# A decoder layer pair in float32: the shift row and the ones row at partition 32 of each stack half, written by the engines

### What does this kernel compute?

```python
q = q / math.sqrt(D)                                   # D = 16, H = 16, t = 4096
scores = jnp.einsum('bhqd,bhkd->bhqk', q, k)
scores = jnp.where(causal[None, None], scores, -jnp.inf)
attn = jax.nn.softmax(scores, axis=-1)
out = jnp.einsum('bhqk,bhkd->bhqd', attn, v)
```

### What was edited?

The spare row of each half moves from partition 48 to partition 32, between the second and the third copy, where an engine can write it. VectorE computes the shift as one number, and ScalarE, VectorE and GpSimd write the rows from it: the first chunk's shift rows by ScalarE and VectorE, all ones rows and the later chunks' shift rows by GpSimd. The transfers of these rows are gone from the bounded path. Each load of a head's 48 rows becomes two transfers, of 32 and of 16 rows. The tensor engine waits for the rows of a chunk beside the chunk's loads.

```diff
+AT_ROW = 2 * D
...
-        BLOCK = QUAD * 16
+        BLOCK = 2 * QUAD * 16
...
-        def shift_rows(eng, s):
-
-            eng.wait_ge(row_ok, 1)
+        def row_of(stack, half, n):
+
+            first, end = CHUNKS[n]
+            return stack[half + AT_ROW:half + AT_ROW + 1, first * GW:end * GW].rearrange("o (g t) -> o g t", t=P)
+
+        def ones_for(n):
+
+            first, end = CHUNKS[n]
+            return k["ones"][0:1, :].unsqueeze(1).to_broadcast([1, (end - first) * GT, P])
...
         def bounded_scalar(act):
-            shift_rows(nc.scalar, 0)
+            act.wait_ge(value_ok, 1)
+            for half in HALVES:
+                nc.scalar.activation(row_of(qs[1], half, 0), ones_for(0), ACT.Copy, scale=value[:, :]).then_inc(early_row, 1)
...
+            for half in HALVES:
+                v.tensor_scalar(row_of(qs[0], half, 0), ones_for(0), value[:, :], None, ALU.mult).then_inc(early_row, 1)
             for r in range(2):
                 v.memset(psO[r][:, :], 0.0).then_inc(zeroed, 1)
...
                     pe.wait_ge(chunk_in[chunk_of(qb)], 2 * BLOCK * (1 + g * (end - first)))
+                    if g == 0:
+                        pe.wait_ge(ones_row, 4 * (chunk_of(qb) + 1))
+                    if g == 0 and qb:
+                        pe.wait_ge(late_row, 4 * chunk_of(qb))
...
-            pe.wait_ge(ones_in, ONES)
-            pe.wait_ge(rows_in, 4 * 16)
+            pe.wait_ge(early_row, 4)
...
         def bounded_gpsimd(pool_eng):
-            pass
+            for n in range(1, len(CHUNKS)):
+                one_rows(n)
+                for s in range(NSTK):
+                    for half in HALVES:
+                        nc.gpsimd.tensor_scalar(row_of(qs[s], half, n), ones_for(n), value[:, :], None, ALU.mult).then_inc(late_row, 1)
+            pool_eng.wait_ge(late_row, 4 * (len(CHUNKS) - 1))
+
+        def one_rows(n):
+
+            for s in range(NSTK):
+                for half in HALVES:
+                    nc.gpsimd.tensor_copy(row_of(ks[s], half, n), ones_for(n)).then_inc(ones_row, 1)
...
                 h, half = QUAD * g + c, HALVES[c % 2]
-                sp.dma_start((qs, ks)[w][c // 2][half:half + SROWS, t0:t1].bitcast(F32),
-                             stacks[w][:, h * D:(h + 1) * D, t0:t1]).then_inc(sem, 16)
+                for n, end, at in ((0, 2, half), (2, COPIES, half + AT_ROW + 1)):
+                    sp.dma_start((qs, ks)[w][c // 2][at:at + (end - n) * D, t0:t1].bitcast(F32),
+                                 stacks[w][n:end, h * D:(h + 1) * D, t0:t1]).then_inc(sem, 16)
...
                 load_columns(sp, 0, 0, *CHUNKS[0], chunk_in[0])
-                one_rows(sp, 1)
-                shift_rows(sp, 1)
...
                 nc.gpsimd.memset(one_row[:, :], 1.0).then_inc(clear, 1)
+                one_rows(0)
...
                 load_columns(act, 1, 0, *CHUNKS[0], chunk_in[0])
-                one_rows(nc.scalar, 0)
...
-                v.tensor_scalar(shift_row[:, :].rearrange("o (g t) -> o g t", t=P),
-                                k["ones"][0:1, :].unsqueeze(1).to_broadcast([1, GT, P]), product[:, :], -SLACK,
-                                ALU.mult, ALU.mult).then_inc(row_ok, 1)
+                v.tensor_scalar(value[:, :], product[:, :], -SLACK, None, ALU.mult).then_inc(value_ok, 1)
+                dve.wait_ge(value_ok, 1)
```

More of the change, by code:

```diff
@@ L502, in attend @@
         one_row = pool.sb("one_row", [2, GW])
-        shift_row = pool.sb("shift_row", [1, GW], F32R)
+        value = pool.sb("value", [1, 1])
         vs = [pool.sb(f"vs{u}", [P, NT, 32]) for u in range(2)]
@@ L530, in attend @@
             pool.sem(n) for n in ("longest_ok", "lengths_ok", "both_ok", "rest_ok", "product_ok", "bound_ok"))
-        row_ok, rows_in, ones_in = (pool.sem(n) for n in ("row_ok", "rows_in", "ones_in"))
+        value_ok, early_row, late_row, ones_row, ones_in = (
+            pool.sem(n) for n in ("value_ok", "early_row", "late_row", "ones_row", "ones_in"))
         chunk_in = [pool.sem(f"chunk_in{n}") for n in range(len(CHUNKS))]
@@ L543, in attend @@
         CLEARED = 1
-        ONES = len(HALVES) * NSTK * 16
+        ONES = NSTK * 16
         CHAIN = 2
@@ L741, in general_sync @@
                 sp.wait_ge(chunk_in[n], 2 * BLOCK)
-            sp.wait_ge(rows_in, len(HALVES) * 16)
+            sp.wait_ge(clear, CLEARED)
+            sp.wait_ge(ones_row, 4)
+            load(sp, 0, 0)
+            for s in range(NSTK):
+                rows = ks[s][SROWS:MROWS, :].rearrange("o (g t) -> o g t", t=GW)
+                sp.dma_start(rows.bitcast(F32), one_row[:, :].unsqueeze(1).to_broadcast([2, G, GW])).then_inc(ones_in, 16)
             store_shift(0, uses(FIRST, "T"))
@@ L756, in general_gpsimd @@
             g = nc.gpsimd
+            pool_eng.wait_ge(ones_row, 4)
             for u in range(2):
@@ L865, in run @@
                         if fresh:
-                            if h >= 0:
-                                pe.wait_ge(stack_in[s], STACK * (h + 1 + s) // 2)
+                            pe.wait_ge(stack_in[s], STACK * ((h + 1) // 2 + 1))
                             fresh = False
@@ L914, in general_tensor @@
             pe.wait_ge(ones_in, ONES)
-            for n in range(len(CHUNKS)):
-                pe.wait_ge(chunk_in[n], 2 * BLOCK)
             run(FIRST, -1, -1, NSTK - 1, 0, 0)
```

### What does the profiler show before the change?

The page is one execution under the profiler, slowest core; times in us unless marked ns, Lnnn a source line. Parts: engine busy times, 40 slices in busy tenths (PEclk is TensorE's granted clock), DMA queues, the critical chain, the costliest instruction groups (busy, mean ns, idle before and its releaser), DMA issues. The chain is left out here.

```text
span 2548.1 us, 36566 instructions
## 1 busy us (share of the span) xinstructions
PE 2264.7 (89%) x14607; PEld 1289.2 (51%) x14607; DVE 1053.4 (41%) x1955; ACT 1529.0 (60%) x2134; POOL 617.7 (24%) x524
## 2 busy tenths in 40 slices
PE   8779999999999999988786689997798999649998
PEld 4423223322332332338674578886354555429997
DVE  4421002100210120106566545653677777456664
ACT  4469999999999999974322244553222222115554
POOL 0000000000000000000334356764244334343543
PEclk9879999999999999998897889998898999869999
DMA  6611011001100100013001046663100000133442
GB/s 245 242 79 43 7 38 44 13 8 45 38 13 10 52 9 1 1 59 105 24 23 66 19 127 159 150 163 44 61 17 17 34 17 17 57 108 75 120 120 29
DMA packets 115921, 159.27 MB, mean 63 GB/s; under 512 B 16320, under 2 KB 78272, under 8 KB 115360
## 3 DMA queue, kind: packets, MB, share of 16 engines
q1 hardware_dynamic: 95504, 128.00, 14.7%
q0 software_dynamic: 19968, 27.96, 6.3%
q10 hardware_dynamic: 272, 0.88, 0.1%
HBM read 98.79 MB, written 57.57 MB: 61 GB/s over the span
## 5 line engine op out<-in xcount | busy, mean ns | idle before, releaser
L599 ACT ACTIVATE att_ring<-att_scores 128x1024 f32<-128x1024 f32 (+1 forms) x1088 | 975.8, 1229 | 28.3 <-PE att_scores L658 27.7
L677 PE MATMUL att_psO<-att_ring,values_vall 128*17 128x512 f32 (+3 forms) x4608 | 561.6, 565 | 0.4 <-ACT att_ring L599 0.4
L658 PE MATMUL att_scores<-att_qs,att_ks 49*128 49x512 f32 (+3 forms) x2304 | 483.5, 467 | 29.5 <-DMA att_qs<-att_shift_row 28.9
L658 PEld LDWEIGHTS att_scores<-att_qs,att_ks 49*128 49x128 f32 x2304 | 207.5, 185 | 567.2 <-ACT att_ring L599 517.6
L609 DVE TENSOR_TENSOR att_ring<-att_ring,const_tri 128x512 f32<-128x512 f32 x128 | 88.5, 692 | 821.3 <-ACT att_ring L599 817.0
L1078 POOL COPY out_os<-first_o 128x1024 f32<-128x1024 f32 x8 | 8.2, 1036 | 1049.3 <-POOLq L928 1021.0
L677 PEld LDWEIGHTS att_psO<-att_ring,values_vall 128*17 128x17 f32 x4608 | 79.9, 95 | 139.5 <-issue 117.4
L2071 POOL TENSOR_TENSOR lin_spread<-lin_qsT,const_head 128x1024 f32<-128x1024 f32 x64 | 120.2, 1900 | 71.9 <-issue 36.8
L2383 PE MATMUL lin_psA<-lin_spread,lin_kexp 128*128 128x512 f32 x256 | 133.3, 649 | 4.6 <-POOL lin_spread L2071 1.2
L1845 POOL DMA_INDIRECT acc_dram<-rt_y,rt_to x64 | 110.7, 1730 | 79.7 <-DVE rt_y L1924 65.1
L46 PE MATMUL moe_psY<-moe_w,moe_hid 128*128 128x256 f32 x960 | 125.8, 286 | 2.4 <-DVE moe_hid L2791 2.4
(11 more groups left out here) (354 smaller groups left out, 3135.1 us busy)
## 6 DMA issues: line engine op xcount, KB each, us to landing
experts_w<-L_ffn_w SPq DMA_DIRECT2D x16, 1024.0 KB, 7.0
qstack_dram<-first_o SPq DMA_DIRECT2D x24, 512.0 KB, 4.6
kstack_dram<-first_o SPq DMA_DIRECT2D x24, 512.0 KB, 5.1
att_qs<-qstack_dram SPq DMA_DIRECT2D x96, 96.0 KB
att_ks<-kstack_dram SPq DMA_DIRECT2D x96, 96.0 KB
first_o<-L_ffn_Wg SPq DMA_DIRECT2D x16, 512.0 KB, 3.8
first_o<-L_ffn_Wu SPq DMA_DIRECT2D x16, 512.0 KB, 4.8
first_o<-L_ffn_Wd SPq DMA_DIRECT2D x16, 512.0 KB, 6.2
```

The source lines that it names most:

```text
L599: nc.scalar.activation(dst, src, ACT.Exp).then_inc(p_ok, 1)
L658: ins = t.matmul(scores[step % BUFS][:, c % 2, at:at + width(i)], ks[c // 2][half:half + SROWS + 1, kt * P:(kt + 1) * P], qs[c // 2][half: ...
L677: ins = t.matmul(psO[b % 2][32 * c:32 * c + D + 1, GW - w:], vall[:, kt, QUAD * g + c, :], slot(i)[:, place_of(i, c):place_of(i, c) + w], ...
```

### How fast was the old version?

| | |
|---|---|
| time, median of 3 (lowest to highest) | 2549.37 us (2548.92 to 2549.48) |
| the profiled execution | 2549.9 us |
| its span | 2548.1 us |
| TensorE busy | 2264.7 us (89%) |
| ScalarE busy | 1529.0 us (60%) |
| VectorE busy | 1053.4 us (41%) |
| GpSimd busy | 617.7 us (24%) |

### What happened to the run time?

The kernel needs nearly the same time, 0.37% more.

| | before | after |
|---|---|---|
| time, median (lowest to highest) | 2549.04 us (2547.64 to 2549.48), 7 runs | 2558.14 us (2555.68 to 2559.53), 7 runs |
| ratio | | 1.0037, 95% interval 1.0028 to 1.0047 |
| span of the profiled execution | 2548.1 us | 2556.1 us |
| loads issued to first scores | 112.76 to 142.19 us: 29.4 | 111.46 to 141.63 us: 30.2 |
| second chunk's first scores | 162.66 us | 167.67 us |

What follows compares the result with a forecast made beforehand. The prediction took the start of attention, waiting for loads on three DMA engines, to bound the kernel. A gain of 4 us less 0.5 us at the second chunk gave 2546.0 us, between 2542 and 2551.

Steps and rivals of the forecast that it cites:

- Attention's start waits for loads that run on three DMA engines: At attention's start: first scores wait 28.86 us for transfers, with three of sixteen DMA engines busy at some 26 GB/s each.
- Without the row transfers and with the cut, the scores start near 138 us, 4 us earlier: At attention's start: first scores can begin near 138 us instead of 142.19, a gain of 4 us.
- The cut costs the busiest engine one row more for each first load, at the 26 GB/s of before: In the first chunk's loads: the busiest engine brings 17 rows instead of 16 per load, 557 kB in 21.4 us.
- The second chunk lands when it is due, 0 to 1 us late: At the second chunk's first scores: due and loaded at about 158.5 us, so 0 to 1 us becomes new wait.
- GpSimd's late rows are in time: In attention's later chunks: GpSimd's rows should be done before their chunks are due, with no cost given.
- The strongest way to the other side, a one-copy transfer on a single engine, near 2600 us: One-copy loads on one engine: 32 rows instead of 16, first scores near 158, about 2600 us; chance of slower 0.13.

### Why was the prediction wrong?

The prediction was 2546 us, 3 us less than before, between 2542 and 2551; the kernel took 2558.14 us, 9 us more than before.

The main cause of the slowdown is the cut of each 48-row load into a two-copy and a one-copy transfer. With that cut as the only edit to the kernel before, it took 2561.88 us against 2549.15, 12.7 us more. With the whole change but the cut (the engine-written row at partition 0, the 48 rows behind it in one transfer) it took 2547.67 us, no difference that can be measured. The change as made took 2558.14 us against 2549.04.

- **Attention's start waits for loads that run on three DMA engines.** Right: the DMA share was 0.19 at 77 GB/s. With each copy as a transfer of its own, on sixteen engines, and the rows written by engines, the first scores came 15.7 us after the issue and the kernel took 2539.63 us; with the same engine-written rows and loads on three engines it was 25.6 us and 2547.67 us. The Trainium skill, "DMA: Bandwidth & Descriptors", section "Why a DMA increments its semaphore by 16 and not by 1", says that a transfer from SyncE or ScalarE runs on the largest number of engines up to 16 that divides the slowest dimension of both sides. By that rule the shapes here give 3 (48 and 3), 2 (32 and 2) and 16 (16 and 16); the shares of 0.19, 0.13 and 1.05 agree.
- **Without the row transfers and with the cut, the scores start near 138 us, 4 us earlier.** The row transfers alone account for the 4: with the rows written by engines and whole loads, first scores came 25.6 us after the issue instead of 29.4, 3.8 us less. That left nothing for the cut. The bytes counted for the busiest engine, 598 kB before and 557 after, give 1.6 of the 4 us; for the other 2.4 the prediction gave no row. Measured with the cut, the scores started at 141.63 us instead of 142.19, 30.2 us after the issue.
- **The cut costs the busiest engine one row more for each first load, at the 26 GB/s of before.** This is the step that failed. Eight rows of 4 KB at that rate are 1.3 us; with the rows engine-written on both sides of the comparison, the cut made the time from issue to first scores 30.2 us instead of 25.6, 4.6 us more. The count of rows was right, the time of a row was not. The trace's records of single DMA packets show why. With two or three engines at work a packet of 4 KB takes 0.16 us. While a one-copy transfer runs on sixteen, the two engines that hold the queue of two-copy rows are held up: their packets take up to 0.44 us beside a one-copy transfer of 4 KB rows, and up to 0.77 us beside one of the third chunk's 8 KB rows. At the start, where the last stores end and many engines work, it is up to 1.28 us:

| stretch, 4 KB packets | median | 90% below | longest | mean |
|---|---|---|---|---|
| before, 114 to 118 us | 0.16 us | 0.27 | 0.42 | 0.190 |
| after, 114 to 118 us | 0.31 us | 0.99 | 1.28 | 0.465 |
| before, 141 to 149 us | 0.16 us | 0.16 | 0.16 | 0.161 |
| after, 149 to 159 us | 0.16 us | 0.29 | 0.73 | 0.201 |
| each copy its own transfer, 121 to 127 us | 0.42 us | 0.48 | 0.51 | 0.420 |

  What one such transfer costs the two engines can be estimated from those records. From 146.8 to 150.9 us no one-copy transfer ran, and they moved 52 rows of 4 KB, one in 0.157 us on each. From 141.6 to 167.7 us each moved some 126 rows of 4 KB and 5 or 6 of 8 KB (308 packets of 4 KB and 67 of 8 KB, less 14 on other engines for each of eight one-copy transfers), which undisturbed would take 21.5 us instead of 26.0. So each of the eight held the two engines up by about 0.6 us, beside the time of its own row: 0.3 us for each of the second chunk's four, and 0.8 us for each of the third chunk's four. These last were issued before the second chunk had landed and account for 3.2 of the 4.5 us.
- **The second chunk lands when it is due, 0 to 1 us late.** Wrong by the same step: the wait was 5.66 us. Clock added to it. TensorE had stood idle for that wait, and from 168 to 175 us it was granted 0.65 of 2.4 GHz instead of 1.00 (1.2 GHz in the first part, 2.4 in the rest); ScalarE was busy for 4.68 us of these 7, against 6.82 before. So 5.0 us of delay at the second chunk were 6.9 us when the fourth query block began, and 7.0 at the end of attention.
- **GpSimd's late rows are in time.** Right as to time, but what they do to VectorE was left out: a mask of 0.69 us took up to 3.98 us beside them. With the later rows written by ScalarE in the idle time before the scores, every mask took 0.69 us again, and the kernel still 2557.47 us, since the wait behind them grew from 5.66 to 8.10 us. So this is not the cause of the loss. In the kernel without the cut it is the likely reason that nothing was gained: its 3.8 us at the start had shrunk to 0.8 us at the second chunk, with such masks in between. The Trainium skill, "SBUF — State Buffer", section "SBUF: two separate sides", says that VectorE with two inputs from SBUF and a GpSimd operation that reads SBUF shut each other out for a whole instruction. The mask has two such inputs. The trace agrees that the mask waits, but not that it waits for the whole instruction: in the three kernels with these GpSimd writes, each of the ten masks that a multiplication slowed ended 1.2 us before the multiplication's recorded end, and masks that began within its last microsecond ran in 0.69 us.
- **The strongest way to the other side, a one-copy transfer on a single engine, near 2600 us.** It did not happen: those transfers spread over sixteen, as the share of 0.67 from 116 to 120 us shows. The loss came from the spreading itself.

Why the packets slow each other was not tested. The Trainium skill, "SBUF — State Buffer", section "Door 1: The DMA port swizzle", has eight partitions behind each DMA port and about 27.2 GB/s for a port. A range of 16 partitions would then reach four or five ports, an estimate of 109 to 136 GB/s for one such transfer whatever the number of engines. Two queues together moved 149 to 171 GB/s here, and it fits that three engines with 16 partitions each never slowed. But one queue alone moved 209 GB/s from 128 to 132 us, which fits only if several of its transfers, on different partitions, ran at once, and no run here shows that. Left open are also the last 1 to 2 us of the loss, spread over the stages behind attention.

### What carries over to other kernels?

Before a transfer is cut or reshaped, work out on how many DMA engines each piece runs and what else stands in their queues: a share of 0.19 is three engines, sixteen instead were worth 9.9 us at the start and 8.0 us in the time here, and a small transfer on all engines holds up a large one on two, by 0.3 to 0.8 us each here. Count the transfers of the next stage too, where they are issued before this one's have landed. When an engine is to write a row, put it at the edge of the block, so that the load stays one transfer, and give such writes to an engine that is idle and shares nothing with one on the path.

### What did the runs show of the hardware?

- With 16 partitions to a transfer, sixteen engines moved 149 to 171 GB/s from two queues, at 0.42 us for a packet of 4 KB, and 209 GB/s from one queue; three engines moved 77 GB/s at 0.16 us. Five times the engines gave two to three times the rate.
- Beside GpSimd's multiplications of one partition, VectorE's masks with two inputs from SBUF waited; every one that was slowed, ten in three kernels, ended 1.2 us before the multiplication's recorded end.
- The queues of SyncE and ScalarE shared an engine evenly. In the kernel before ScalarE's queue moved some 39 GB/s of the 77 in the wait; the scores began when that queue was through, while SyncE's had gone on to second-chunk loads.
- GpSimd's multiplication of one partition took 2.8 us for 1024 elements and 5.6 us for 2048, its copy 1.1 and 1.9 us; ScalarE wrote the same rows, eight in 12.76 us.
